# Second cross attention by batch pairs: transposes and query products in pairs, query bias on VectorE

### What does this kernel compute?

```python
x = x + L0_attn(ln(x))              # causal attention
x = x + L0_xattn(ctx_1024, ln(x))   # time-warp alignment
x = x + L0_ffn(ln(x))               # 8 experts, top 2
x = x + L1_attn(ln(x))              # 16 heads, rotary
x = x + L1_xattn(ln(x), ctx_1024, ctx_1024)
x = x + L1_ffn(ln(x))               # 16 experts, top 2, and a shared one
```

```python
q = ln(x) @ Wq + bq                 # 8 x 112 x 256
k = ctx @ Wk + bk;  v = ctx @ Wv + bv
x = x + softmax(q @ k.T / 16) @ v
```

### What does the change do?

Transposes, their copies, and the query products go by pairs of batches, four times, in place of halves, twice. One bank holds the four transposes of a pair (k = 0, 1 side by side, 448 columns), and one bank both output blocks of a pair's queries (2 x 224 columns). The bias and the move of the queries to qxT are on VectorE, two operations of 224 columns a pair, in place of ScalarE's copies of 448. TensorE's scores of batch 0 stand between the queries of pair 1 and the transposes of pair 3, and the scores of batch 1 between the queries of pairs 2 and 3. One wait of VectorE for all eight normed batches is gone.

```diff
-        ln_slots[4], r_qx = [], []
-        for h in range(2):
-            ln_slots[4] += ring.take(act, act)
-            r_qx += ring.take(act, act)
+        turn4, r_qx = {}, {}
+        (turn4[0],) = ring.take(act)
+        (turn4[1],) = ring.take(act)
+        (r_qx[0],) = ring.take(dve)
+        (turn4[2],) = ring.take(act)
+        (r_qx[1],) = ring.take(dve)
...
         for n in range(B + 2):
             if n < B:
                 (r_sc[n],) = ring.take(act)
+            if n == 0:
+                (turn4[3],) = ring.take(act)
+            if n < 2:
+                (r_qx[n + 2],) = ring.take(dve)
...
-            def query(h, m):
-                slot = r_qx[h * KD + m]
-                copy(slot, qxT[:, m, x_cols(h)], bank(slot)[:, 0:HT], ACT.Identity, bias=bqk[:, 0, m:m + 1])
-
-            ln_scale(4, (0, 1))
-            ln_scale(4, (2,))
-            ln_turned(4, None, (0,))
-            ln_scale(4, (3,))
-            query(0, 0)
-            query(0, 1)
-            ln_turned(4, None, (1,))
-            query(1, 0)
-            query(1, 1)
+            for q4 in range(B // 2):
+                ln_scale(4, (q4,))
+                if q4 < B // 2 - 1:
+                    pair_turned(turn4[q4], q4)
...
+                if b == 0:
+                    pair_turned(turn4[3], 3)
...
-            for h in range(2):
-                ln_turn(4, (h,))
-                wait_act(ln_slots[4][h * KD + KD - 1])
+            def queries(q4):
+                wait_act(turn4[q4])
+                cols = slice(2 * q4 * T, (2 * q4 + 2) * T)
+                dst = bank(r_qx[q4])
                 for m in range(KD):
-                    slot = r_qx[h * KD + m]
-                    dst = bank(slot)[:, 0:HT]
                     for k in range(KD):
-                        last = mm(dst, wq1[:, k, m * 128:(m + 1) * 128], NT[:, k, x_cols(h)], k == 0, k == KD - 1)
-                    filled(last)
+                        last = mm(dst[:, m * 2 * T:(m + 1) * 2 * T], wq1[:, k, m * 128:(m + 1) * 128], NT[:, k, cols],
+                                  k == 0, k == KD - 1)
+                filled(last)
+
+            pair_turn(turn4[0], 4, 0)
+            pair_turn(turn4[1], 4, 1)
+            queries(0)
+            pair_turn(turn4[2], 4, 2)
+            queries(1)
             for n in range(B + 2):
                 if n < B:
-                    if n % HB == 0:
-                        wait_act(r_qx[n // HB * KD + KD - 1])
+                    wait_dve(r_qx[n // 2])
...
+                if n == 0:
+                    pair_turn(turn4[3], 4, 3)
+                if n < 2:
+                    queries(n + 2)
...
-            ve.wait_ge(s["norm_ready"], 5 * B)
+
+            def queries_moved(q4):
+                cols = slice(2 * q4 * T, (2 * q4 + 2) * T)
+                src = bank(r_qx[q4])
+                for m in range(KD):
+                    ins = v.tensor_scalar(qxT[:, m, cols], src[:, m * 2 * T:(m + 1) * 2 * T], bqk[:, 0, m:m + 1], None, ALU.add)
+                empty(r_qx[q4], ins)
+
+            queries_moved(0)
+            queries_moved(1)
...
+                if n < 2:
+                    queries_moved(n + 2)
```

### What did one profiled run look like?

How to read it: one execution, slowest core, us unless ns; L and a number is a source line. 1 busy time by engine, 2 the same in 40 slices (tenths; PEclk the granted TensorE clock), 3 DMA queues, 4 the chain that set the end, 5 groups by cost and what they waited for, 6 DMA issues and landing times.

```text
span 629.5 us, 9016 instructions
## 1 busy us (share of the span) xinstructions
PE 472.0 (75%) x2802; PEld 376.3 (60%) x2802; DVE 400.3 (64%) x1352; ACT 234.3 (37%) x670; POOL 185.8 (30%) x272
## 2 busy tenths in 40 slices
PE   6988999050002288699999996899999798799980
PEld 6974547040001035598899995778777475689850
DVE  6047765999989986453543257677874155756545
ACT  2357760030000421304344303389984545034300
POOL 6003260030000002135668324511102411366354
PEclk9988999675556599869999999999999999899995
DMA  5300111139410088712212140050005401045623
GB/s 169 116 24 1 37 28 24 37 55 149 72 16 0 10 269 274 163 26 68 69 55 72 50 134 1 2 169 1 2 2 156 145 1 59 27 135 167 136 85 115
DMA packets 48801, 49.07 MB, mean 78 GB/s; under 512 B 14656, under 2 KB 41908, under 8 KB 48532
## 3 DMA queue, kind: packets, MB, share of 16 engines
q1 hardware_dynamic: 40996, 33.37, 18.8%
q0 software_dynamic: 7760, 15.14, 10.2%
HBM read 36.14 MB, written 9.31 MB: 72 GB/s over the span
## 4 chain that ended last, share of the span: by engine, by line
PE 51%; DVE 28%; ACT 5%; issue 4%; SPq 4%; DMA 4%; POOL 2%; another core or an unknown queue 1%; DVEq 0%; ACTq 0%; POOLq 0%
PE ps L1143 45%; DVE big L1768 7%; PE ps L1146 6%; DVE mtmp L1763 4%; SPq L573 2%; DVE big L2118 1%; DVE rk L2110 1%; DVE big L1809 1%; DVE big L1810 1%; ACT N_r L921 1%; DVE big L1843 1%; SPq L569 1%; ACT big L893 1%; DMA big<-scattered 1%; DMA big<-in_L_attn_wo 1%
## 5 line engine op out<-in xcount | busy, mean ns | idle before, releaser
L1143 PE MATMUL ps<-ident 128*128 128x128 f32 (+1 forms) x304 | 63.2, 372 | 78.9 <-DVE big L1801 60.0
L1143 PEld LDWEIGHTS ps<-ident 128*128 128x128 f32 x304 | 46.0, 233 | 86.5 <-DVE big L1801 60.4
L1143 PE MATMUL ps<-ctxT_r,big 128*128 128x128 f32 (+1 forms) x616 | 83.2, 285 | 2.5 <-issue 1.2
L1143 PEld LDWEIGHTS ps<-ctxT_r,big 128*128 128x128 f32 (+1 forms) x616 | 75.8, 191 | 7.0 <-issue 5.0
L1768 DVE TENSOR_TENSOR_SCAN big<-mtmp,big 32x47 f32<-32x47 f32 x248 | 62.6, 287 | 11.6 <-DMA big<-Vc_r 11.6
L1143 PE MATMUL ps<-big 112*128 112x112 f32 (+6 forms) x458 | 61.6, 312 | 3.7 <-issue 3.4
L893 ACT ACTIVATE big<-ps 112x448 f32<-112x448 f32 (+5 forms) x63 | 38.4, 640 | 53.6 <-PE ps L1146 34.4
L1143 PEld LDWEIGHTS ps<-big 112*128 112x128 f32 (+5 forms) x458 | 51.7, 186 | 7.9 <-issue 4.3
L893 ACT ACTIVATE ctxT_r<-ps 128x256 f32<-128x256 f32 (+3 forms) x74 | 30.9, 433 | 60.5 <-PE ps L1146 34.6
L1146 PE MATMUL ps<-ident,big 112*112 112x112 f32 (+5 forms) x289 | 40.5, 277 | 13.4 <-DVE big L2118 4.4
L1146 PEld LDWEIGHTS ps<-ident,big 112*112 112x112 f32 (+5 forms) x289 | 30.5, 144 | 27.7 <-DVE big L1843 10.2
(11 more groups left out here) (269 smaller groups left out, 927.7 us busy)
## 6 DMA issues: line engine op xcount, KB each, us to landing
big<-in_L_ffn_W SPq DMA_DIRECT2D x16, 512.0 KB, 7.2
routed<-Vc_r SPq DMA_DIRECT2D x29, 128.0 KB
big<-in_ctx SPq DMA_DIRECT2D x4, 750.0 KB
ctxT_r<-in_ctx POOLq DMA_DIRECT2D x4, 750.0 KB, 20.5
big<-in_L_ffn_Wg SPq DMA_DIRECT2D x16, 128.0 KB, 2.4
big<-in_L_ffn_Wu SPq DMA_DIRECT2D x16, 128.0 KB, 2.5
big<-in_L_ffn_Wd SPq DMA_DIRECT2D x16, 128.0 KB, 2.5
normed<-N_r SPq DMA_DIRECT2D x2, 896.0 KB, 5.3
```

The source lines that it names most:

```text
L1143: return nc.tensor.matmul(dst, lhsT, rhs, start=first, stop=last)
```

### How fast was the old version?

| what | value |
|---|---|
| median of 3 runs | 635.02 us |
| runs, lowest and highest | 634.96 and 660.84 us |
| profiled execution, its own time | 631.45 us |
| its span, first to last instruction | 629.5 us |
| TensorE busy, granted clock | 472.0 us (75%), 0.888 of full |
| the stretch of the change | 486.90 to 502.30 us of the span |

### What did the forecast say?

TensorE, with 3.76 us of holes before the scores of batch 2, was taken as the bound; starting those 2.4 us earlier gives 635.02 - 2.4 = 632.6 us, range 628.5 to 636.5.

### Faster or slower?

The changed kernel takes 632.61 us in the median of 16 runs (628.68 to 660.06), the kernel before 635.43 us (16 runs, 632.29 to 662.45). A group of the executions of every kernel lies some 25 us above the rest: the ratios leave those out, and from the profiles that fell in it (e3, e4, e9, e11 and e12) only lengths are read. By the bound of 2% this is no change, and clear of noise it is a small gain. I had forecast 632.6 us and 2.4 us.

A forecast was written before the change was run, and what follows sets the result against it.

The forecast's parts named there:

- bound of 2%: Whole kernel: a change of 2%, 12.7 us, is what a measurement can surely tell from none; within it 0.96.
- hole before pair 1: TensorE idles from 487.35 to 489.2, between the transposes of pairs 0 and 1: 1.85 us in one hole.
- copy of pair 3 ahead of its need: ScalarE copies pair 3's transposes by 497.1, TensorE needs them at 498.1: 1.0 us of slack.
- The walk along three queues: New order stepped through with profiled durations: scores of batch 2 start at 499.9 instead of 502.30, 2.4 us earlier.
- The sum by holes: TensorE's holes fall from 3.76 to 2.15 us, so 1.6 us, plus 0.7 to 0.8 us from two holes less.
- What costs nothing: VectorE's bias, first exponentials, GpSimd's bias add, banks and transfers were all claimed to be in time, off the path.
- slack of 2.0 us: Pair 0's queries reach their bank at about 491.5, needed at 493.5: 2.0 us against 0.8 for VectorE's moves.
- the copy in front of the norm of pair 1: On ScalarE, pair 0's copy moves the norm of pair 1 from 487.20 to 488.05; TensorE then idles 1.85 us.
- The rival of the blocked VectorE: VectorE's pair 1 move waits for GpSimd's add on a shared port: 0.8 us slower, 635.8; chance 0.08.
- the rival of dearer hand-overs: ScalarE chain of copy, norm, transposes: each hand-over 0.2 us dearer, gain only 1.8 us, 633.2; chance 0.10.
- The rival of a clock that takes the gain back: Earlier arrival meets the later clock dip (541.57 to 549.68) otherwise: 4.1 or only 0.7 us faster; chance 0.17.
- at the place of the change I expect none: No clock dip expected in the changed stage, as the clock was 1.00 from 487 to 491 with less work.

The follow-up runs named there:

- e3: Kernel before, halves and order kept, only the bias and move of the queries on VectorE instead of ScalarE; ratio to the kernel before 1.0016.
- e4: Changed kernel with ScalarE's norm of each next pair put ahead of the copy of the present pair; stage 11.67 us, ratio to the kernel before 0.9919.
- e9: Kernel before with spare products filling TensorE's holes behind the last value product; ratio to the kernel before 0.9946.
- e11: Changed kernel profiled once more, unchanged; no ratio, first transposes to scores of batch 2 took 12.85 us, from there to routed token transposes 52.14 us.
- e12: Changed kernel with norm ahead of copy and TensorE's later holes filled by spare products, repeat run; the two runs' ratios to before: 0.9890 and 0.9847.
- e1: Changed kernel with the bias and move of the queries back on ScalarE; stage 12.86 us, ratio to the kernel before 0.9940.
- e8: Kernel of e4 run again on another chip for comparison; stage 11.65 us, ratio to the kernel before 0.9950.
- e10: Kernel before profiled once more, unchanged; no ratio, stage 18.29 us, from scores of batch 2 to routed token transposes 52.40 us.

### Why was the prediction right?

Against its steps, with times from the first transposes on (486.90 in the prediction, 485.13 in the new profile):

| step | predicted | measured |
|---|---|---|
| hole before pair 1 | 1.85 | 1.76 |
| queries of pair 0 start | 2.75 | 2.72 |
| hole before pair 2 | 0.3 | 0.23 |
| scores of batch 0 | 6.6 | 6.59 |
| scores of batch 1 | 9.9 | 9.76 |
| scores of batch 2 | 13.0 | 12.85 |
| VectorE, two adds | at most 0.8 | 0.81 |
| copy of pair 3 ahead of its need | 1.0 | 1.09 |

- **The walk along three queues was right**, to 0.15 us over 13 us. The sum by holes was too: brackets of 3.76 us before and 1.99 us after make 1.77 us, and the other 0.78 us stand in no bracket (forecast: 1.6, and 0.7 to 0.8). Every price came from a row of the same shape or one next to it, and the order of each engine was followed. The 0.73 us from transposes to copy was an upper value, as said; the row now is 485.78 - 485.13 = 0.65.
- **What costs nothing was right.** Bias on VectorE, GpSimd's add and the banks left no bracket on TensorE. The adds themselves were mis-sized: one takes 0.446 us in the mean, over the 0.36 to 0.42 foretold, and two overlap to 0.81 us, just over the bound; the slack of 2.0 us hid it. e1 and e3 show it from both sides: the move alone is worth 0.2 us and in the pair order nothing.
- **The change was said to cost something too**, the copy in front of the norm of pair 1. e4 and e8 show that this was 1.2 us, so the order could have given 3.75 us.
- **The rival of the blocked VectorE did not come.** The adds at 495.10 lie inside GpSimd's add (492.11 to 496.64) and take the 0.81 us of those outside. The rule of the Trainium skill, page "SBUF — State Buffer", section "Who interferes with whom", names the tensor-scalar as one that can take the shared port pair, when its operands meet further conditions; for this one, which reads PSUM, the trace shows no such wait.
- **Nor did the rival of dearer hand-overs**, which had ScalarE as the bound at 1.8 us: the two holes measured 1.76 and 0.23 us, a little less than taken.
- **The rival of a clock that takes the gain back came true in the profile, and not in the comparison.** In the profiled execution the rest was 3.2 us longer, more than the whole gain and more than the 1.7 us that I had as its bound, because there were two dips of 6.8 us where the prediction had room for one of 3.4. But e10 and e3 have such a length with the order of the kernel before, and so it is scatter of both.
- **One step was wrong**, and the number did not suffer: "at the place of the change I expect none", drawn from a clock of 1.00 in the one profile of before. e3, e9 and e10 have a dip just there. So the median of before may hold a cost that its profile lacked, while the pair order, whose first products come at most 2.72 us after the first transposes in place of 3.98, did not meet it in ten profiles. If half of the executions before had it, at some 2 us, 1 us would come on top of the 2.55. The measured 3.6 us (2.3 to 5.0) fits with it and without it, so the share of the clock stays open, and that the shorter stretch is why no dip came is argued from few counts, not isolated by a run.
- **The median of 632.61 us against 632.6 is luck.** The kernel before came out at 635.43 us and not at 635.02, and the gain is only known to lie between 2.3 and 5.0 us. What was right is the stage, 2.55 us against 2.4.

### What carries over to other kernels?

Where an engine hands work around a ring of others, split the work until each hand-over is covered by something already waiting, and then look again at who stands in front of whom in each in-order queue: here the pairs gave 1.6 us, the scores as cover 0.95, and one swap on ScalarE another 1.2. Moving an operation to an idle engine gave nothing where the engine that had it stood idle at that moment. A gain of a few microseconds is read from the length of its stage in the trace; before comparing spans, look at the granted clock on both sides, and take more than one profile, since a dip may be missing from the one at hand.

### What I had not expected of the hardware

The clock of TensorE at 1.2 GHz came and went between executions of the same kernel: the same stretch of the kernel before took 48.37 us once and 52.40 us another time, and the same eight query records 3.27 or 6.18 us. Twenty-one spare products in holes of 0.7 to 2.5 us, whose results nobody reads, brought that stretch with pairs to 46.72 to 46.76 us in three profiles; with the swap on ScalarE the total was 0.9890 and 0.9847 of before in two comparisons. The start of the stage also differed from 484.19 to 490.74 us among the profiled executions under 640 us, by work ahead of it that none of these kernels changed; that was not followed up.
